# A graph layer's edge loop: ReLU on ScalarE, a predicated copy, masked edges a position earlier, seven flow buffers, and 192 groups ordered by source instead of 160

### What is the reference?

```python
h = jnp.maximum(_layernorm(x, axis=-1), 0.0)
edge_in = jnp.concatenate([h[col], edge_attr], axis=1)
out_mask = (row < col)[:, None]
in_mask = (row > col)[:, None]
flow_out = segment_sum(_mlp2(edge_in, Wo1, bo1, Wo2, bo2) * out_mask, row)
flow_in = segment_sum(_mlp2(edge_in, Wi1, bi1, Wi2, bi2) * in_mask, row)
flow = jnp.concatenate([flow_in, flow_out], axis=1)
x = x + _mlp2(flow, Wn1, bn1, Wn2, bn2)          # _mlp2: relu(relu(h@W1+b1)@W2+b2)
```

### Which lines change?

`SPACING` goes from (3, 4, 4, 5, 5) to (3, 4, 4, 4, 4, 4): six batches of 32 instead of five, so 192 groups are ordered and 590 scattered, instead of 160 and 622. In the edge phase ScalarE applies the ReLU to `ps_z`, without the masks, and VectorE copies the inward half over the outward half where the inward mask is set, in place of the masked ReLU and the addition. The masked edges of position i + 1 are made in position i, with three buffers instead of two; `both` has three buffers instead of two, `flow_sb` and `slot_u` seven instead of four. `col` is copied for scattered groups alone, without masks and keys. The placing of the units (`lay_out`) is as it was. In the preparation GpSimd subtracts `dst` from `src`, ScalarE writes the mask columns, the projections have a ring of three and are stored by SyncE, and an edge that is repeated or has equal ends is given a source behind the nodes. The repair phase, which runs only if a flag is set, is adapted.

```diff
-SPACING = (3, 4, 4, 5, 5)
+SPACING = (3, 4, 4, 4, 4, 4)
...
+BOTHS = 3
+MASKEDS = 3
+FLOWS = 7
...
+        def message(n):
+            return both[:, n % BOTHS, :, 1, :]
...
+            def mask(n):
+                group = plan.group[n]
+                dve.wait_ge(edges_in[n % 4], turns(n))
+                if n >= MASKEDS:
+                    dve.wait_ge(transposed, n - MASKEDS + 1)
+                nc.vector.tensor_tensor(
+                    masked[:, n % MASKEDS, :, :, :],
+                    edges_sb[:, n % 4, :, :].unsqueeze(2).to_broadcast([P, TILES, 2, FEAT]),
+                    cols[:, group, C_MASKS].rearrange("p (t d) -> p t d", d=2).unsqueeze(3)
+                    .to_broadcast([P, TILES, 2, FEAT]), ALU.mult).then_inc(masked_made, 1)
+
+            mask(0)
             for i in range(N + LAG + 1):
...
-                    nc.vector.scalar_tensor_tensor(
-                        both[:, j % 2, :, :, :].rearrange("p t d f -> p (t d) f"),
-                        ps_z[:].rearrange("p (m f) -> p m f", f=FEAT), 0.0,
-                        col[:, j % 4, C_MASKS].unsqueeze(2).to_broadcast([P, 2 * TILES, FEAT]),
-                        ALU.max, ALU.mult).then_inc(both_made, 1)
...
-                    nc.vector.tensor_tensor(message[:, j % 2, :, :], both[:, j % 2, :, 0, :],
-                                            both[:, j % 2, :, 1, :], ALU.add).then_inc(message_made, 1)
...
+                if plan.at(j):
+                    dve.wait_ge(both_made, j + 1)
+                    nc.vector.copy_predicated(
+                        message(j), cols[:, plan.group[j], C_IN].unsqueeze(2).to_broadcast([P, TILES, FEAT]),
+                        both[:, j % BOTHS, :, 0, :]).then_inc(message_made, 1)
+                if plan.at(i + 1):
+                    mask(i + 1)
...
+                if plan.at(c):
+                    act.wait_ge(second_done, c + 1)
...
+                    act.activation(both[:, c % BOTHS, :, :, :].rearrange("p t d f -> p (t d f)"), ps_z[:],
+                                   ACT.Relu).then_inc(both_made, 1)
...
-                    act.activation(flow_sb[:, k % 4, :, :].rearrange("p t f -> p (t f)"),
+                    act.activation(flow_sb[:, k % FLOWS, :, :].rearrange("p t f -> p (t f)"),
                                    ps_f[:, 0:TILES * FEAT], ACT.Copy).then_inc(flow_made, 1)
```

More of the change, by code:

```diff
@@ L24 @@
 EPS = 1e-5
-EARLY = 27
+EARLY = 21
 LATE = 9
@@ L48 @@
 SAMES = 5
+BOTHS = 3
+MASKEDS = 3
+FLOWS = 7
+C_USED = slice(0, 8)
 C_SLOT = slice(0, TILES)
@@ L55 @@
 C_OUT = slice(2 * TILES + 1, 4 * TILES, 2)
-C_KEY = slice(4 * TILES, 5 * TILES)
-FIELDS = 5 * TILES
+FIELDS = 4 * TILES
 class Shapes:
@@ L71, in __init__ @@
         self.blocks = -(-self.groups // P)
-        assert self.repeated % TILES == 0 and (self.repeated // TILES) % 32 == 0
+        assert self.repeated % TILES == 0 and self.padded > n_nodes
         assert self.groups >= 16 and n_edges >= GROUP and WINDOW <= self.padded
@@ L227, in gnn_kernel @@
     order_keys = dram("order_keys", (sh.sorted_blocks * P, GROUP))
+    key_cols = dram("key_cols", (P, sh.groups * TILES), I16)
     bases = dram("bases", (sh.blocks, P), I32)
@@ L345, in prepare @@
     FIRST = 4
+    RING3 = 3
     with ExitStack() as ctx:
@@ L357, in prepare @@
         out_r = sb("out_r", [P, NB, GROUP])
-        key_r = src_i[:].bitcast(F32)
+        src_r = src_i[:].bitcast(F32)
+        key_r = src_r
+        apart = out_r[:].bitcast(I32)
         rows_u = dst_i[:].bitcast(U16).rearrange("q b (k e) -> q b k e", k=2)
@@ L369, in prepare @@
         place = sb("place", [P, TILES])
-        differ = sb("differ", [P, SORTED, TILES])
+        differ = sums[:, 82:82 + SORTED * TILES // FEAT, :].rearrange("p j f -> p (j f)").rearrange(
+            "p (g t) -> p g t", t=TILES)
+        assert SORTED * TILES % FEAT == 0
         w_node = sb("w_node", [P, 2 * HID])
         b_row = sb("b_row", [1, B_END])
-        b_rest = sb("b_rest", [1, B_END])
+        b_rest = sums[0:1, 100:103, :].rearrange("p j f -> p (j f)")[:, 0:B_END]
         b_parts = sb("b_parts", [1, 3, B_END], BF16)
@@ L384, in prepare @@
         hT = sb("hT", [P, 2, STEP, P])
-        proj_parts = sb("proj_parts", [P, 2, 2 * STEP, PARTS, HID], BF16)
+        proj_parts = sb("proj_parts", [P, RING3, 2 * STEP, PARTS, HID], BF16)
         proj_rest = sums[:, 0:56, :].rearrange("p j f -> p (j f)").rearrange("p (r m h) -> p r m h", r=2, h=HID)
-        third_row = sb("third_row", [P, P // PARTS + 1, PARTS])
+        third_row = sums[:, 96:99, :].rearrange("p j f -> p (j f)")[:, 0:P + 1].rearrange("p (m k) -> p m k", k=PARTS)
+        key_col = sb("key_col", [P, sh.groups, TILES], I16)
         ps_hT = ctx.enter_context(nc.psum_tensor("ps_hT", [P, 2 * 512], F32))
@@ L415, in prepare @@
         third_made = sem("third_made")
-        slots_made = sem("slots_made")
-        proj_stored = [sem(f"proj_stored{r}") for r in range(2)]
+        subtracted = sem("subtracted")
+        out_copied = sem("out_copied")
+        proj_stored = [sem(f"proj_stored{r}") for r in range(RING3)]
         base_made = sem("base_made")
@@ L428, in prepare @@
         key_copied = sem("key_copied")
-        masks_made = sem("masks_made")
+        key_stored = sem("key_stored")
         flag_tr = sem("flag_tr")
@@ L443, in block_groups, with column_psum @@
             return slice(b * P, min((b + 1) * P, sh.groups))
-        def column_psum(n):
-            q = min(P, sh.groups - n // 2 * P)
-            return ps_col[:, 512 * (n % 2):512 * (n % 2) + 512].rearrange("p (t q) -> p q t", t=TILES)[:, 0:q, :]
+        def column_psum(b, bank):
+            q = min(P, sh.groups - b * P)
+            return ps_col[:, 512 * bank:512 * bank + 512].rearrange("p (t q) -> p q t", t=TILES)[:, 0:q, :]
         def nodes_of(s):
@@ L459, in _ @@
                              ids[0:whole * P * GROUP].rearrange("(b q e) -> q b e", q=P, e=GROUP)).then_inc(ids_in, 16)
-                for at, n, e0 in ((0, odd, whole * P * GROUP), (odd, 1, sh.last_e0), (odd + 1, P - odd - 1, 0)):
+                for at, n, e0 in ((0, odd, whole * P * GROUP), (odd + 1, P - odd - 1, 0)):
                     sp.dma_start(ids_i[at:at + n, whole, :],
                                  ids[e0:e0 + n * GROUP].rearrange("(q e) -> q e", e=GROUP)).then_inc(ids_in, 16)
+                again = sh.last_e0 + sh.repeated
+                for a, b, taken in ((sh.last_e0, again, dst), (again, sh.edges, ids)):
+                    sp.dma_start(ids_i[odd:odd + 1, whole, a - sh.last_e0:b - sh.last_e0],
+                                 taken[a:b].rearrange("(q e) -> q e", q=1)).then_inc(ids_in, 16)
             sp.wait_ge(zero_made, 1)
             clear_tables(sp, keep["zeros"], pieces, tables_zeroed, 0, EARLY)
+            lot = 2 * STEP * PARTS * HID
+            for s in range(steps):
+                sp.wait_ge(third_made, s + 1)
+                sp.dma_start(proj.rearrange("(p m) n -> p (m n)", p=P)[:, s * lot:(s + 1) * lot],
+                             proj_parts[:, s % RING3, :, :, :].rearrange("p m k h -> p (m k h)")
+                             ).then_inc(proj_stored[s % RING3], 16)
+                clear_tables(sp, keep["zeros"], pieces, tables_zeroed, EARLY + s, EARLY + s + 1)
             with nc.allow_non_contiguous_dma(reason="one base a group, once"):
@@ L482, in _ @@
                 sp.dma_start(keep["bias3"][k:k + 1, :], b_parts[:, k, :]).then_inc(biases_in, 16)
-            clear_tables(sp, keep["zeros"], pieces, tables_zeroed, EARLY, len(pieces))
+            clear_tables(sp, keep["zeros"], pieces, tables_zeroed, EARLY + steps, len(pieces))
+            sp.wait_ge(key_copied, NB)
+            sp.dma_start(key_cols, key_col[:].rearrange("p g t -> p (g t)")).then_inc(key_stored, 16)
+            sp.wait_ge(key_stored, 16)
+            for r in range(RING3):
+                sp.wait_ge(proj_stored[r], 16 * len(range(r, steps, RING3)))
             sp.wait_ge(biases_in, 16 * 3)
@@ L511, in _ @@
             pool.memset(zeros[:], 0.0).then_inc(zero_made, 1)
+            pool.wait_ge(src_in, 16 * 5)
+            pool.wait_ge(dst_in, 16 * 5)
+            pool.tensor_tensor(apart, src_i[:], dst_i[:], ALU.subtract).then_inc(subtracted, 1)
             pool.wait_ge(rstd_made, 1)
@@ L525, in third @@
                 pool.wait_ge(second_made, s + 1)
[L526 to L532, removed]
+                pool.tensor_tensor(proj_parts[:, s % RING3, :, 2, :], proj_rest[:, s % 2, :, :],
+                                   proj_parts[:, s % RING3, :, 1, :], ALU.subtract).then_inc(third_made, 1)
+            for s in range(2):
+                norm(s)
+            for s in range(steps):
+                if s + 2 < steps:
+                    norm(s + 2)
+                third(s)
         @block.scalar
@@ L572, in first_part @@
                     act.wait_ge(proj_done, 2 * s + part + 1)
-                    if part == 0 and s >= 2:
```

(160 more changed lines are left out.)

58 lines of the change are left out of this document (23 added, 35 removed).

### Where does the old version spend its time?

The page is one execution under the profiler, slowest core; times in us unless marked ns, Lnnn a source line. Parts: engine busy times, 40 slices in busy tenths (PEclk is TensorE's granted clock), DMA queues, the critical chain, the costliest instruction groups (busy, mean ns, idle before and its releaser), DMA issues. The chain is left out here.

```text
span 5247.9 us, 111514 instructions
## 1 busy us (share of the span) xinstructions
PE 4494.0 (86%) x32218; PEld 3467.0 (66%) x32218; DVE 4128.8 (79%) x15813; ACT 1982.2 (38%) x4211; POOL 4053.4 (77%) x2541
## 2 busy tenths in 40 slices
PE   3388889999989998989998999899999988888865
PEld 2355666777767776766776676667777766777643
DVE  5567678888989988888888888877888887787834
ACT  2355554444444443444343343333333332222212
POOL 2368887788878777778888888888888888888872
PEclk8689999999999999999999999999999999999877
DMA  6377776666666666666666666666666665555565
GB/s 199 138 157 124 124 134 113 106 110 109 111 115 106 113 105 103 108 115 108 104 108 103 101 108 100 116 106 106 103 106 103 101 106 81 80 83 86 77 128 183
DMA packets 920795, 588.68 MB, mean 112 GB/s; under 512 B 682464, under 2 KB 803553, under 8 KB 917866
## 3 DMA queue, kind: packets, MB, share of 16 engines
q1 hardware_dynamic: 458276, 439.77, 29.8%
q0 software_dynamic: 358944, 85.39, 28.3%
q10 hardware_dynamic: 102980, 56.32, 3.8%
HBM read 419.38 MB, written 161.77 MB: 111 GB/s over the span
## 5 line engine op out<-in xcount | busy, mean ns | idle before, releaser
L1347 POOL DMA_INDIRECT flow<-flow_sb,slot_u x2488 | 3965.7, 1594 | 911.1 <-issue 686.9
L1183 PE MATMUL ps_s<-tile_sb,hot 128*128 128x193 bf16 x11454 | 1238.0, 254 | 36.2 <-DVE hot L1050 35.8
L1289 ACT ACTIVATE hidden<-ps_h 128x512 f32<-128x512 f32 x782 | 467.3, 598 | 1798.2 <-PE ps_h L1242 1798.2
L1183 PEld LDWEIGHTS ps_s<-tile_sb,hot 128*128 128x128 bf16 x11454 | 1040.9, 103 | 129.4 <-DVE hot L1050 82.0
L1050 DVE TENSOR_SCALAR hot<-count,offset 128x512 bf16<-128x512 uint16 (+1 forms) x3426 | 1087.3, 377 | 5.1 <-issue 0.3
L1229 PE MATMUL ps_z<-w_second,hidden 128*128 128x128 f32 x6256 | 982.7, 304 | 0.0
L1229 PEld LDWEIGHTS ps_z<-w_second,hidden 128*128 128x128 f32 x6256 | 822.3, 205 | 188.0 <-issue 188.0
L1216 PE MATMUL ps_t<-ident,masked 128*128 128x128 f32 x3128 | 509.2, 287 | 470.6 <-DVE masked L1097 457.2
L1239 PE MATMUL ps_h<-maskedT,w_edge 128*128 128x512 f32 x1564 | 873.7, 642 | 0.0
L1251 PEld LDWEIGHTS ps_f<-message,same 128*128 128x128 f32 x4976 | 665.6, 194 | 241.2 <-issue 209.5
L1068 DVE SCALAR_TENSOR_TENSOR both<-ps_z,col 128x512 f32<-128x512 f32 x782 | 535.3, 685 | 367.8 <-PE ps_z L1229 364.9
(11 more groups left out here) (128 smaller groups left out, 3401.4 us busy)
## 6 DMA issues: line engine op xcount, KB each, us to landing
keys_sb<-row_keys SPq DMA_DIRECT2D x622, 256.0 KB
edges_sb<-in_edge_attr SPq DMA_DIRECT2D x782, 128.0 KB
order_sb<-order_keys SPq DMA_DIRECT2D x160, 256.0 KB
flow<-flow_sb,slot_u POOLq DMA_INDIRECT x2488
stash<-in_order ACTq DMA_DIRECT2D x160, 196.0 KB
tile_sb<-stash SPq DMA_DIRECT2D x80, 392.0 KB, 3.9
window<-proj SPq DMA_DIRECT2D x782, 31.5 KB
keys_sb<-row_keys SPq DMA_DIRECT2D x160, 128.0 KB
```

Of the source, the lines that this page charges most:

```text
L1183: last = nc.tensor.matmul(ps_s[:, q % 3, side * SPAN:(side + 1) * SPAN], hot[:, u % HOT, b * P:(b + 1) * P], tile_sb[:, unit["lot"] % FIN, ...
L1289: act.activation(hidden[:, b % 2, :], ps_h[:], ACT.Relu).then_inc(hidden_made, 1)
L1347: pool.indirect_dma_start(out=tables[c], out_offset=bass.IndirectOffsetOnAxis(ap=slot_u[:, k % 4, t:t + 1], axis=0), in_=flow_sb[:, k % 4, ...
```

### How long did it take before?

| | before |
|---|---|
| time, median of 3 runs | 5247.0 us (5245.2 to 5258.89) |
| the profiled execution: time, span | 5249.64 us, 5247.9 us |
| TensorE busy | 4494.0 us (86%) |
| VectorE busy | 4128.8 us (79%) |
| ScalarE busy | 1982.2 us (38%) |
| GpSimd busy | 4053.4 us (77%) |

### Did it help?

New time over old: 0.9566, so faster.

| | before | after |
|---|---|---|
| time, median | 5252.94 us (4 runs) | 5025.48 us (4 runs, 5016.92 to 5034.23) |
| ratio, 95% interval | | 0.9566 (0.9539 to 0.9594) |
| the profiled execution: time, span | 5249.64 us, 5247.9 us | 5030.84 us, 5029.1 us |
| TensorE busy | 4494.0 us (86%) | 4521.4 us (90%) |
| VectorE busy | 4128.8 us (79%) | 3896.8 us (77%) |

The kernel is faster by 4.3%. The first view is of busy time by window in the kernel after, columns as in the earlier trace rows: two windows with one group in four ordered, and the 26 positions that carry the units of the last batch.

What follows compares the result with a forecast made beforehand. It took VectorE with TensorE, or GpSimd's transfers, as the bound. Behind position 96, 640 x 5.75 + 20 x 7.5 + 26 x 14 = 4194 us against 4339 saves 145 us: 5102, predicted as 5100 us, between 5015 and 5220.

Steps and rivals of the forecast that it cites:

- two limits: Edge loop before, behind position 96: TensorE and VectorE with one in four ordered, GpSimd's transfers with fewer; 6.1 us a position.
- two things: Edge loop: masked ReLU of 685 ns moved from VectorE to ScalarE; masked edges made a position early, TensorE having waited 73 us in 1000.
- The beat: Edge loop after, one group in four ordered: 5.75 us a position over 640 positions, TensorE running with few gaps.
- GpSimd's own limit: Edge loop after, one group in four ordered: 12 transfers in four positions, 5.65 us a position.
- The crowded end: Last batch's units fall on 26 positions instead of about 91: 14 us each, where GpSimd needs 7.5.
- seven of them would cover little of it: Positions with the last batch's units: seven buffers cover little of 14 us each against GpSimd's 7.5.
- The sum: Behind position 96: 4339 us before, 4194 us after, saving 145 us.
- The remaining positions: Positions without ordering, behind position 96: 7.5 us each, 110 of them before and 20 after.
- the preparation I leave as it is: Preparation, ahead of the edge loop: taken as unchanged, no saving counted.
- The other side: Edge loop stays at 6.1 us as TensorE and ScalarE wait for each other: about 5325 us; chance of slower 0.14.

### Why was the prediction right, and where it was short?

The prediction was 5100 us, in a range from 5015 to 5220; the kernel took 5025.48 us.

**The main cause.** The edge loop goes through one group of 512 edges a position; an ordered group needs no transfer by GpSimd, a scattered one four. Before, the loop had two limits, both at 6.1 us a position. Where one group in four is ordered, VectorE and TensorE together were the limit (88% and 92% busy, with GpSimd at 78%); where one in five is, it was GpSimd's transfers. The change lowers both at once. The lighter loop runs one in four at 5.82 us, and there GpSimd is at its limit again, one transfer each 1.94 us and 84% busy, the share at which it was the limit before. The new spacing has 128 transfers fewer, and transfers are what is left to save. From position 96 to the last transfer this gave 150.6 of the 218.8 us by which the profiled execution became shorter. Neither half does it alone. With the lighter loop, everything else of the change and the old spacing the kernel took 5169.97 us (ratio 0.9827), with one in five still at 6.14 us, and some 29 us of that gain are the earlier first transfer; with the new spacing alone, in the old loop, it took 5413.87 us (1.0285); with both 5025.48 us (0.9566). By themselves the halves come to 1.1% slower; together they are 4.3% faster.

**What freed the loop.** The prediction named two things, the ReLU that left VectorE and the masked edges (the input of TensorE's first step) made a position ahead. Both are needed. With the ReLU on VectorE again the kernel took 5269.96 us and the beat, the time from one position to the next, was 6.02 us. With the masked edges in their own position again it took 5589.92 us at 6.35 us, slower than before the change: the copy on VectorE then waits for ScalarE's ReLU, 156.8 us in 1000 us, and the edges for TensorE stand behind it. TensorE's granted clock alone does not explain the shorter beat: from 1500 to 2500 us it was 0.97 before and 0.99 after, but 0.98 in the kernel with the ReLU on VectorE, whose beat stayed at 6.02 us. The third buffers of `both` and `masked` were in every run with the lighter loop, and no run takes them apart. The Trainium skill, "Perfetto Trace Analysis", section "Optimizing Scalar/DVE Operations", says that offloading to ScalarE may make sense where VectorE is saturated. VectorE was busy 88% there before, and these runs agree under one condition: the move paid only once what the next engine waits for had been taken out from behind it.

**The beat.** It was forecast as 5.75 us and is 5.82. GpSimd's own limit was reckoned as 5.65 us, 12 transfers in four positions, which is 1.88 us for one; it issues one each 1.94 us, so the limit itself is 5.82. About half of that difference is the reckoning: where GpSimd was the limit before it issued 262 in 500 us, one each 1.91, which gives 5.72. The other half is that the transfers became longer, 1623 ns in the mean instead of 1594. Over 640 positions the beat costs 45 us more than the sum had (3725 instead of 3680).

**The crowded end.** The units of the sixth batch fall on 26 positions near the end, where a batch's units had 91 before. These were forecast at 14 us each and took 327 us, 12.6 each. The step was right and its size 37 us too large. The prediction gave no working for the 14 us; in the trace VectorE is busy 318 of the 327 us and TensorE 305, so the two run beside each other nearly all the time. GpSimd waits for messages for 84 us of it, so the loss is real. GpSimd's messages wait in buffers (`flow_sb`). That seven of them would cover little of it was right: with four the kernel took 5049.53 us, 24 us more. The crowd costs most where TensorE needs something of VectorE in the same position: 465.5 us in the old loop, 457.5 us with the masked edges in their own position, 428.7 us with the ReLU on VectorE. So the rearrangement also pays for the end of the sixth batch, which was not foreseen.

**The sum.** From position 96 to the last transfer the sum saved 145 us (4339 to 4194), and the traces show 150.6 us (4395.1 to 4244.5). That agreement is in part luck. The beat and the crowded end were off by 45 and 37 us in opposite directions. The remaining positions, reckoned at 7.5 us each, were too short on both sides, mostly as they leave out the emptying of the pipeline behind the last one: 192 us instead of 150 after, 889 instead of 825 before, and most of that cancels.

**The step that was short** is "the preparation I leave as it is", with the first 96 positions left out. Position 0 starts 29.2 us earlier, at 237.5 us instead of 266.7, and these positions take 39.9 us less. The two are 69 of the 75 us by which 5100 us was too high. The earlier start belongs to the preparation: the kernel with only the spacing changed starts at 265.9 us, all with the new preparation between 235.9 and 240.5 us. In the trace before, ScalarE waited 54.4 us of the first 250 us for the stores of the projections to free their buffer:

```profile
ACT proj_parts L575 <- DMA proj<-proj_parts: 54.4, 12, 7.7
```

With a ring of three buffers, stored by SyncE, this wait is gone. That this is the whole of the 29 us was not isolated. The 39.9 us are mostly no faster work: the 256 transfers of these positions take 496.9 us after and 488.5 before. They are the lead of the loop over GpSimd, and with four buffers 21 of the 40 us are gone; the other 19 were not taken apart. They count because the loop comes to the crowded end that much earlier, where GpSimd is not the limit.

**The other side.** The forecast for a slower kernel, 5325 us with a beat that stays at 6.1 us because engines wait for each other in VectorE's place, did not come. Waits of that kind are possible: with the masked edges in their own position again the beat was 6.35 us, and the waits go round through TensorE, ScalarE and VectorE.

### What carries over to other kernels?

When two stages have the same beat for different reasons, look for the pair of changes that lowers both limits; measured alone, one half can look small and the other harmful. Moving an operation from a busy engine to an idle one adds a hand-over, so first move whatever another engine needs early ahead of the operation that now waits. Before adding one more batch of deferred work, count the positions that are left for it to run in, and count the preparation and the lead of the loop in the sum too.

### What did the runs show that was not expected?

A transfer on GpSimd became longer with the change: 1594 ns in the mean before, 1623 after. The minimum (1549 ns) and the median (1555 ns) are the same, so some of them became longer, not all. Over 2360 transfers 29 ns are 68 us, over a quarter of what 128 fewer transfers save at 1.9 us. The mean was 1604 ns with the spacing alone and 1598 ns with the ReLU on VectorE; in the other kernels with the ReLU on ScalarE it was 1607 (old spacing), 1620 (masked edges in place) and 1626 (four buffers). The predicated copy by itself is not the cause, since the kernel with the ReLU on VectorE has it too. What makes them longer was not isolated. The Trainium skill, "Perfetto Trace Analysis", section "DMA Instruction — SWDGE (GPSIMD)", says that the profile ends such an instruction when its descriptors are written, not when the data have moved. The runs show nothing against it, and nothing that tests it; by it, what grew is the writing of descriptors.
